# Both expert layers as plain-float products on the four 64x64 blocks of TensorE, with a new order on all engines

## The edit

Both expert layers become plain-float products of 64x64 (64 rows of contraction by 64 outputs). Two tiles, k and k+1, are made together: four products, one for each block of the array, into two banks. `xn2` is one copy of the normalised tile (one row in each half of the partitions), and the split weights, `z1_hi`, `z1_lo`, the five subtractions on GpSimd, the five high copies on ScalarE and the two low copies on VectorE per turn are gone. In the second layer odd tiles have the two experts' halves exchanged, and `w_l3`, `nc2col` and `ehalf` have a second form for them. `z1` has eight buffers. The order of calls is new on every engine. A count (`sem_inc`) that nothing waits for stands ahead of every group of four.

```diff
-LEAD = 3
+LEAD = 4
 L_TILES = [("l1", _k) for _k in range(LEAD)]
-for _k in range(8):
-    if _k + LEAD < 8:
-        L_TILES.append(("l1", _k + LEAD))
-    L_TILES.append(("l2", _k))
+for _k in range(0, 8, 2):
+    L_TILES += [("l2", _k), ("l2", _k + 1)]
+    L_TILES += [("l1", _i) for _i in range(_k + LEAD, min(8, _k + LEAD + 2))]
...
-        xn2 = sb("xn2", [128, 2, 2, TOK], F32R)
+        xn2 = sb("xn2", [128, 2, TOK])
...
-        z1 = sb("z1", [128, 4, TOK])
-        z1_hi = sb("z1_hi", [128, 4, TOK], F32R)
-        z1_lo = sb("z1_lo", [128, 4, TOK], F32R)
+        z1 = sb("z1", [128, 8, TOK])
...
 # GpSimd, order of a turn (first_power and what follows)
                 biased_residual()
-                low_hidden(3)
-                low_hidden(4)
-                low_hidden(5)
+                conv_out_low()
                 second_power()
-                low_hidden(6)
-                low_hidden(7)
                 chunk_sums()
                 split_x(it + 1, (q + 1) % 2)
-                conv_out_low()
                 output_states()
...
 # ScalarE, hidden(k)
-                        after(act, l2_done, dd if k >= 4 else dd - 1, 8, k - 3 if k >= 4 else k + 5)
+                        after(act, l2_done, dd - 1, 8, k + 1)
...
-                        if k >= SPLIT_FROM:
-                            nc.scalar.activation(z1_hi[:, k % 4, :], g, ACT.Relu, bias=c1col[:, k // 2:k // 2 + 1])
-                        nc.scalar.activation(z1[:, k % 4, :], g, ACT.Relu, bias=c1col[:, k // 2:k // 2 + 1])\
+                        nc.scalar.activation(z1[:, k, :], g, ACT.Relu, bias=c1col[:, k // 2:k // 2 + 1])\
                             .then_inc(z1_ready, 1)
...
 # VectorE: gone
-                def second_low_parts(s, buf):
-                            V.tensor_tensor(lo, v, hi.bitcast(F32), ALU.subtract).then_inc(xn_ready[1], 1)
 # VectorE, order of a turn after the change
+                softmax_max, centre(0), gating(0..3), channel_sums(0), gating(4), variance(0), gating(5..7),
+                softmax_sum, softmax_reciprocal, gating(8), softmax_weights, weights_high, weights_low,
+                normalise(0), conv_out_low, second_residual, spread_weights, centre(1), expert(0), expert(1),
+                channel_sums(1), variance(1), carry, expert(2), normalise(1), expert(3), chunk_rotation,
+                router_sums, expert(4..7), chunk_scan, split_rows, state_rotation, finish
...
 # TensorE
+            def free_pair(it, q, idx, read=0):
+                last = {}
+                for i in (idx, idx + 1):
+                    prev = g_previous(it, q, i)
+                    if prev and not (prev[0] == "l1" and prev[2] == LAG["l1"] and prev[1] < read):
+                        kind, k, back = prev
+                        last[kind, back] = max(k, last.get((kind, back), 0))
+                for (kind, back), k in last.items():
+                    after(pe, {"s": gate_ready, "l1": z1_ready, "l2": z2_ready}[kind], it - back, PER[kind], k + 1)
+                return [bank[g_bank(q, i)][:, 0:TOK] for i in (idx, idx + 1)]
...
-                def l1(k):
-                        mm(o, w_l1_hi[:, ws], xn2[:, q, k % 2, :], True, False)
-                        mm(o, w_l1_lo[:, ws], xn2[:, q, k % 2, :], False, True).then_inc(l1_done, 1)
-
-                def l2(k):
-                        if k < SPLIT_FROM:
-                            mm(o, w_l2[:, k // 2, :], z1[:, k % 4, :]).then_inc(l2_done, 1)
-                            return
-                        mm(o, w_l2_hi[:, k // 2, :], z1_hi[:, k % 4, :], True, False)
-                        mm(o, w_l2_lo[:, k // 2, :], z1_hi[:, k % 4, :], False, False)
-                        mm(o, w_l2_hi[:, k // 2, :], z1_lo[:, k % 4, :], False, True).then_inc(l2_done, 1)
+                def l1_pair(k):
+                    if valid(dd):
+                        if k == 0:
+                            after(pe, xn_ready[1], dd)
+                        o = free_pair(it, q, G_TILES.index(("l1", k)))
+                        quarters_next()
+                        for par, rows in enumerate(halves):
+                            for e in range(2):
+                                ws = slice(C * (k + e), C * (k + e) + C)
+                                ins = mm(o[par][halves[e], :], w_l1[rows, ws], xn2[rows, q, :])
+                            ins.then_inc(l1_done, 1)
+
+                def quarters_next():
+                    pe.sem_inc(quarters_begun, 1)
+
+                def l2_pair(k):
+                    if valid(dd):
+                        after(pe, z1_ready, dd, 8, k + 2)
+                        o = free_pair(it, q, G_TILES.index(("l2", k)), k + 2)
+                        quarters_next()
+                        for par, columns in enumerate((halves, other)):
+                            for e, rows in enumerate(halves):
+                                ins = mm(o[par][columns[e], :], w_l2[rows, k // 2, halves[e]], z1[rows, k + par, :])
+                            ins.then_inc(l2_done, 1)
...
 # TensorE, the end of a turn after the change
+                conv_outer, mix_product(0..7), own_tokens, states_to_output, weights_turn, l1_pair(0), l1_pair(2),
+                second_turn, weights_spread, l2_pair(0), l1_pair(4), first_turn_back, mix_product(8), l2_pair(2),
+                l1_pair(6), chunk_inputs, second_turn_back, l2_pair(4), l2_pair(6), l3(0..7)
```

More of the change, by code:

```diff
@@ L28 @@
 GBANKS = 4
-SPLIT_FROM = 3
 TURN_BACK_AT = 1
@@ L73, in g_previous @@
             if g_bank((parity + back) % 2, i) == bank and valid(it - back - LAG[kind]):
-                return kind, k, it - back - LAG[kind]
+                return kind, k, back + LAG[kind]
             i -= 1
@@ L170, in build @@
         w_l1 = sb("w_l1", [128, NE * C])
-        w_l1_hi = sb("w_l1_hi", [128, NE * C], F32R)
-        w_l1_lo = sb("w_l1_lo", [128, NE * C], F32R)
         w_l2 = sb("w_l2", [128, NQ, 128])
-        w_l2_hi = sb("w_l2_hi", [128, NQ, 128], F32R)
-        w_l2_lo = sb("w_l2_lo", [128, NQ, 128], F32R)
-        w_l3 = sb("w_l3", [128, NQ, C])
+        w_l3 = sb("w_l3", [128, 2, NQ, C])
         c1col = sb("c1col", [128, NQ])
-        nc2col = sb("nc2col", [128, NQ])
+        nc2col = sb("nc2col", [128, 2, NQ])
         c2m = sb("c2m", [128, NQ, 32])
@@ L272, in build @@
         factors_made = sem("factors_made")
-        ffn_weights = sem("ffn_weights")
         dve_chain = sem("dve_chain")
@@ L320, in build @@
         z1_ready = sem("z1_ready")
-        z1lo_ready = sem("z1lo_ready")
         l2_done = sem("l2_done")
         z2_ready = sem("z2_ready")
+        quarters_begun = sem("quarters_begun")
         l3_part = sem("l3_part")
@@ L339, in build @@
         bt_done = [sem("bt_done0"), sem("bt_done1")]
-        xhi_ready = [sem("xhi_ready0"), sem("xhi_ready1")]
         xn_ready = [sem("xn_ready0"), sem("xn_ready1")]
@@ L424, in _ @@
                 ld("ffn", w_l2[halves[e], :, halves[e]], w2v[e])
-            ld("ffn", w_l3[:], d["L0_ffn_Wo"].rearrange("(q e) h k -> (e h) q k", e=2))
+            w3e = d["L0_ffn_Wo"].rearrange("(q e) h k -> e h q k", e=2)
+            for par, rows in enumerate((halves, other)):
+                for e in range(2):
+                    ld("ffn", w_l3[rows[e], par], w3e[e])
             ld("ffn", bo_raw[:], d["L0_ffn_bo"])
@@ L501, in body @@
                 c, a, b, y, dd = it, it - 1, it - 2, it - 3, it - 4
[L503 to L508, removed]
                 def first_power():
@@ L624, in second_turned_back @@
                     after(act, bt_done[1], s)
[L625 to L628, removed]
+                    nc.scalar.copy(xn2[:, q, :].rearrange("p (g t) -> p g t", t=T),
+                                   bank[B_M][:, 0:TOK].rearrange("p (t g) -> p g t", t=T)).then_inc(xn_ready[1], 1)
             def split_outer(n, buf):
@@ L725, in body @@
                 tanh(3)
+                softmax_exp()
                 output_rows()
-                softmax_exp()
                 tanh(4)
+                square(0, b, q)
                 tanh(5)
@@ L731, in body @@
                 tanh(7)
-                square(0, b, q)
                 tanh(8)
                 conv_out()
+                conv_out_high()
+                last_gated_high()
                 hidden(0)
-                last_gated_high()
                 hidden(1)
                 hidden(2)
+                hidden(3)
                 spread_copies()
-                hidden(3)
+                square(1, y, r)
                 hidden(4)
                 hidden(5)
-                square(1, y, r)
                 normalised()
-                conv_out_high()
+                residual()
                 hidden(6)
@@ L748, in body @@
                 normalised_again()
-                residual()
                 split_outer(it + 1, r)
             split_outer(0, 0)
-            drive(act, body, {4: lambda: act.wait_ge(ffn_weights, 1)})
```

(120 more changed lines are left out.)

## The computation

```python
t = unfold3x3(x)                                   # [B, 3136, 576]
h1 = relu(t @ W1 + b1)
h = (t * sigmoid(h1 @ W2 + b2)) @ W3 + b3
h = h + recurrence(layernorm(h))
x = layernorm(h)
w = softmax(mean(x, axis=0) @ Wr + br)
g = relu(bn(einsum('bfd,edh->bfeh', x, ffn_W1) + ffn_b1))     # first expert layer
g = relu(bn(einsum('bfeh,ehk->bfek', g, ffn_W2) + ffn_b2))    # second expert layer
y = einsum('bfeh,ehd->bfed', g, ffn_Wo) + ffn_bo
h = h + einsum('bfed,fe->bfd', y, w)
```

## Baseline

| | |
|---|---|
| time of the profiled execution | 971.44 us |
| its span | 969.5 us |
| PE busy | 900.7 us (93%), 5613 records |
| VectorE (DVE) busy | 854.8 us (88%) |
| ScalarE (ACT) busy | 571.5 us (59%) |
| GpSimd (POOL) busy | 528.2 us (54%) |
| granted TensorE clock, mean | 0.989 |
| chain that ended last | PE 52%, DVE 17%, issue 13%, POOL 11%, ACT 4% |

### One profiled run, no edit

One profiled execution on the slowest core, in us unless ns is written; L12 is line 12 of the kernel. 1 busy time (PEld: TensorE's weight loads), 2 busy tenths in 40 slices (PEclk: granted clock), 3 DMA queues, 4 the chain that ended last, 5 costly groups with the idle time before them and its releaser, 6 DMA issues.

```text
span 969.5 us, 19157 instructions
## 1 busy us (share of the span) xinstructions
PE 900.7 (93%) x5613; PEld 641.7 (66%) x5613; DVE 854.8 (88%) x1617; ACT 571.5 (59%) x1089; POOL 528.2 (54%) x482
## 2 busy tenths in 40 slices
PE   0778899999999999999999999999999999999886
PEld 0546677677677767676776776776777677776654
DVE  6779998998999988999899999998999999988973
ACT  3344556656665657565666576566656575656443
POOL 3344475456645664466545754566456644665542
PEclk9999799999999999999999999999999999999999
DMA  4321012201220122102220222022201221000000
GB/s 87 61 59 40 17 39 48 49 9 40 47 47 16 31 47 47 29 18 47 47 39 8 47 47 47 5 42 47 47 15 32 47 47 33 26 1 11 10 10 19
DMA packets 130615, 34.05 MB, mean 35 GB/s; under 512 B 123758, under 2 KB 130454, under 8 KB 130582
## 3 DMA queue, kind: packets, MB, share of 16 engines
q1 hardware_dynamic: 129918, 33.19, 16.1%
q10 hardware_dynamic: 664, 0.45, 0.2%
HBM read 27.20 MB, written 6.42 MB: 35 GB/s over the span
## 4 chain that ended last, share of the span: by engine, by line
PE 52%; DVE 17%; issue 13%; POOL 11%; ACT 4%; DMA 1%; SPq 1%; DVEq 0%; ACTq 0%; POOLq 0%
PE bank L1192 47%; DVE gated L997 6%; DVE xnt L985 5%; POOL z_lo L507 4%; POOL rstd L520 3%; PE bank L1296 2%; PE bank L1288 2%; ACT gate L645 1%; POOL h2c L527 1%; ACT h L700 1%; POOL gated_lo L534 1%; POOL rstd L514 1%; PE bank L1315 1%; DVE hsum L956 1%; DMA logs<-in_L_attn_gamma_log_dram 1%
## 5 line engine op out<-in xcount | busy, mean ns | idle before, releaser
L645 ACT ACTIVATE gate<-bank,b2col 128x448 f32<-128x448 f32 x252 | 145.4, 633 | 123.8 <-PE bank L1192 113.8
L1100 DVE SCALAR_TENSOR_TENSOR z<-bank,nc2col,wbs 128x448 f32<-128x448 f32 x224 | 152.1, 679 | 59.4 <-PE bank L1192 58.4
L709 ACT ACTIVATE z<-bank,c1col 128x448 f32<-128x448 f32 x224 | 140.6, 640 | 73.2 <-PE bank L1192 73.0
L1192 PE MATMUL bank<-z,w_l 128*64 128x448 f32 (+1 forms) x616 | 180.5, 550 | 1.2
L507 POOL TENSOR_TENSOR z_lo<-z,z_hi 128x448 fp32r<-128x448 f32 x140 | 177.8, 1289 | 2.0
L514 POOL TENSOR_TENSOR rstd<-varr,halfpow 112x8 f32<-112x8 f32 x28 | 46.1, 1648 | 189.4 <-DVE varr L972 189.4
L997 DVE SCALAR_TENSOR_TENSOR gated<-gate,xa 128x448 f32<-128x448 f32 x168 | 118.0, 756 | 2.0 <-ACT gate L645 1.0
L1192 PE MATMUL bank<-xn,w_l_hi 128*128 128x448 f32 x224 | 114.4, 511 | 0.0
L1192 PEld LDWEIGHTS bank<-z,w_l 128*64 128x64 f32 (+1 forms) x616 | 61.6, 150 | 58.9 <-issue 38.3
L1192 PE MATMUL bank<-gated,w_mixA 128*64 128x448 f32 x448 | 94.7, 545 | 0.0
L708 ACT ACTIVATE z_hi<-bank,c1col 128x448 fp32r<-128x448 f32 x140 | 90.4, 646 | 4.8 <-PE bank L1192 3.4
(11 more groups left out here) (237 smaller groups left out, 2158.5 us busy)
## 6 DMA issues: line engine op xcount, KB each, us to landing
xa<-in_x_dram SPq DMA_DIRECT2D x56, 112.0 KB, 2.9
out_dram<-ostage SPq DMA_DIRECT2D x56, 112.0 KB
xc<-in_x_dram SPq DMA_DIRECT2D x54, 112.0 KB, 2.8
xb<-in_x_dram SPq DMA_DIRECT2D x54, 110.0 KB, 2.9
xc<-in_x_dram SPq DMA_DIRECT2D x54, 110.0 KB, 2.9
w2raw<-in_L_tok_W_dram ACTq DMA_DIRECT2D x1, 288.0 KB
w_l<-in_L_ffn_W_dram SPq DMA_DIRECT2D x2, 128.0 KB
xc<-in_zeros_dram SPq DMA_DIRECT2D x2, 112.0 KB, 2.9
```

Source lines behind the costliest of these rows:

```text
L645: nc.scalar.activation(gate[:, k % 4, :], g, ACT.Tanh, bias=b2col[:, k:k + 1], scale=0.5)\
L709: nc.scalar.activation(z1[:, k % 4, :], g, ACT.Relu, bias=c1col[:, k // 2:k // 2 + 1])\
L1100: V.scalar_tensor_tensor(z2[:, k, :].rearrange("p (b x) -> p b x", b=NB), g.rearrange("p (b x) -> p b x", b=NB), nc2col[:, k // 2:k // 2 + 1],
L1192: return nc.tensor.matmul(dst, lhsT, rhs, start=start, stop=stop, skip_group_check=True)
```

## On the chip

The kernel after the change takes 886.52 us (median of 4 runs, 885.48 to 888.8); beside it the kernel before took 970.65 us.

A forecast was written before the change was run, and what follows sets the result against it. TensorE was taken to bound the turn: the two layers falling from 8.8 to 6.8 us save 56 us in 28 turns, and lighter VectorE and GpSimd work some 8 us more, giving 905 us, range 865 to 948.

The forecast's parts named there:

- the price of four products: Both expert layers on TensorE: four blocks run together as two halves do, so eight groups cost 8 x 0.75 = 6.0 us.
- The slower case: Expert layers: only two of four blocks overlap, eight groups cost 12 us, 3.2 us a turn more; chance of slower 0.14.
- The cost before: Both expert layers before the change: 3.4 us for the first and 5.4 us for the second, 8.8 us a turn.
- the two layers 2.0 us a turn shorter: Expert layers on TensorE: from 8.8 to 6.8 us a turn, shape changes included; 56 us in 28 turns.
- the rest of the turn 0.3 us shorter: VectorE loses two copies and waits less, GpSimd's subtractions go: 0.3 us a turn more, some 8 us.
- the first layer by itself gains almost nothing: First expert layer, 3.4 us a turn before: almost no gain by itself; the gain is the second layer's.

## Afterwards

### Why the prediction was right, and which terms of it were off

**The main cause.** The kernel fell from 970.65 to 886.52 us because TensorE, which sets the length of a turn, spends less of it on the two expert layers: 6.6 us instead of 9.9, while the turn went from 31.7 to 28.8 us. That TensorE sets the turn shows in the kernel after, where the critical chain from 400 to 700 us holds its records alone. The largest part of it is the second layer on the four 64x64 blocks of the array. With that layer alone put on the whole array again, everything else new, the kernel took 967.78 us, 81 us more; a pair of tiles then held the array for 1.60 us instead of 0.80, and the two layers held it for 9.9 us a turn, as before the change. This is one run, and its distance from 886.52 us is far above the 4 us by which runs of one kernel differ here.

**Four blocks run together.** The prediction took the price of four products from two: two plain-float products on the two column halves let the next work start after 0.90 us, which it split into 0.75 us of products and 0.15 us of emptying, so four on four blocks would also take 0.75 us, and with the changes of shape the two layers would cost 6.8 us a turn. Its rows show only the sum of 0.90; the kernel after bears the split out, and it measured 6.6 us. Four weight loads, one per block, go in each 0.38 us, and a product has two of them. The slower case, in which only two of the blocks overlap and the time is about 1060 us, did not come about. The Trainium skill, "TensorEngine Tiling (Array Packing)", section "Tiling Modes", says that tiles can load weights and multiply in parallel and that a change of the mode drains the array; the trace agrees with both, with four products in 0.75 us and some 0.16 us at the change from two groups to other work (1.66 us for two groups).

**The cost before was put too low.** The prediction counted 8.8 us a turn for the two layers before the change, from the number of products; they held TensorE for 9.9 us. Of the 1.1 us that were missing, 0.46 us is one wait: transposes stood behind VectorE's normalisation, which GpSimd's subtractions beside it had stretched to 1594 ns. With these subtractions left out, TensorE's work being the same, the kernel before took 952.46 us, 18 us less; the normalisation took 680 ns and the wait was gone. The rest is in gaps at changes between plain-float, fp32r and half-array products, such as 0.41 us and not 0.21 us ahead of the third layer; the sum charged changes of shape to the kernel after and none to the kernel before. This part is read from the trace and was not tried by itself.

**Two errors in part cancelled.** The prediction put the two layers 2.0 us a turn shorter, and they were 3.3 us shorter. It put the rest of the turn 0.3 us shorter, for what VectorE and GpSimd no longer do, and the rest was 0.3 us longer. The first error is 36 us in 28 turns and the second 17 us the other way; together the turn got 2.9 us shorter and not 2.3, 82 us and not 65. (The wait of 0.46 us for GpSimd is counted with the layers here; the prediction had meant its 0.3 us for such waits.) So the mechanism was right, and that the time lies as near as 18 us to the forecast is in part luck.

**VectorE's share was put too low, and the first layer's with it.** The prediction said that the first layer by itself gains almost nothing, since 16 fp32r products cost the array as much as four groups on blocks, and allowed 0.3 us a turn for all that VectorE and GpSimd lose. For TensorE that is right: put back, the products took 3.6 us a turn and not 3.4, and the rest of the turn, apart from the stretch in which the third layer waits for VectorE, stayed at 23.9 us. For the kernel it is wrong. The changed first layer also takes two low copies off VectorE, and in the new kernel these are on the path: with the first layer put back as a whole it took 928.06 us, and with nothing changed but two copies of the same size added on VectorE it took 928.96 us, 42 us more. They stand ahead of the last four second-layer tiles, which the third layer's products wait for (1.0 us at the longest, where the wait was 0.2 us). With the first layer put back but no low copies it took 900.82 us; the 14 us that stay go with a wait of 0.5 us a turn for ScalarE's second copy on the same path, which is read from the trace and was not tried by itself. What the copies would cost at another place of the order was not tried.

**The parts don't add up, and should not.** Taking the blocks from the second layer costs 81 us and giving VectorE its copies back costs 42 us, of a change worth 84. After the change TensorE and VectorE are both close to the length of the turn (VectorE is busy 51.9 of 58 us, two turns), and more work on either made the turn longer in these runs. The blocks shortened TensorE's turn; the copies taken off VectorE are what let the turn follow all the way.

**What did not bring it.** Plain floats in place of the high and low products, still on the whole array, brought the kernel before from 970.5 to 958.29 us. The new order brings nothing by itself that these runs show: with it and a second layer on the whole array the kernel took 967.78 us, in one run, 9 us more than the old order with plain floats, though the first layers of the two differ. The new order with the old products was not run. Open is also the count ahead of every group of four products; no run took it away by itself, and the runs with the first layer put back have it ahead of the second layer's groups alone.

### What to carry to other kernels

A contraction of 64 with 64 outputs fills a quarter of the array. Two experts' block-diagonal weights on the whole array pay for their zeros; the same plain-float products on four blocks took half the time here (0.80 us and not 1.60 us for a pair of tiles). For the first layer they were as cheap as a high and low split in fp32r (3.4 us a turn against 3.6), without the copies that the split needs. Before counting such a gain, add up the layers' time from start to start in the timeline, waits and shape changes included, and not from the number of products.

When the engine that sets the turn gets faster, look at which engine is next and what stands ahead of its last output in the order of calls: here two copies of 0.62 us a turn, on an engine that was idle a tenth of the time, were worth half of the gain.

### What was not expected of the hardware

VectorE and GpSimd slowed each other down, in both directions, and the new order moved the loss from one to the other. VectorE's normalisation of the second layer norm, with both operands in SBUF, took 1594 ns before, beside GpSimd's subtractions for the second layer, and 693 ns after; in the kernel before without these subtractions it took 680 ns. Its scan, which had another subtraction of GpSimd beside it before and has none after, went from 1783 to 1117 ns. GpSimd pays instead: the power of the first layer norm, which took 1648 ns before, now stands beside VectorE's gating and takes 2980 ns, and its subtraction of the input tile, now beside two VectorE products with both operands in SBUF, went from 1183 to 2047 ns. The lines of GpSimd in the kernel after, 400 to 700 us:

```profile
L500 POOL TENSOR_TENSOR rstd<-varr,halfpow 112x8 f32<-112x8 f32 x11 | 32.8, 2980 | 25.9 <-DVE varr L942 25.9
L489 POOL TENSOR_TENSOR xa_lo<-xa,xa_hi 128x464 fp32r<-128x464 f32 x10 | 20.5, 2047 | 29.4 <-DVE xa_hi L1014 29.4
```

The Trainium skill, "SBUF — State Buffer", section "Who interferes with whom", says that VectorE instructions with two SBUF inputs and GpSimd instructions that read SBUF contend for a shared pair of ports; these durations agree, on both sides. What GpSimd's longer instructions cost was not tried; no record of GpSimd is on the critical chain of the kernel after from 400 to 700 us.
